# Accumulating DMAs for three weight-block sums, and a wider fast-product block, in a two-stage float32 kernel

## The edit

- NP, the number of plain columns, goes from 96 to 64, and the block width NH from 464 to 480. For each plain pair of matmuls of `plain` the columns go from 480 + 240 to 416 + 208 (the adapter and router take 144 of either part).
- The signs are moved so that the sums of base blocks are all additions: T1 = r01 + r00, T2 = r11 + T1, T4 = r10 + T2, T3 = r11 + r01. S1 of y, the fourth block and two result updates (`take`) change sign for it.
- T1 stays on VectorE, now written where T2 will stand. T2, T3 and T4 are no longer made by VectorE: GpSimd issues three DMAs that add into SBUF. T2 and T3 read a block of the base matrix from HBM again; T4 reads T2 from SBUF. T2 is issued once T1 is split, T3 once r11 is split, and T4 once T2 has landed.
- `t2_lo` on VectorE, in element 1 behind chunk 0, waits for T4's landing, since it overwrites the T2 that T4 reads.

```diff
-    NP = 96
+    NP = 64
     NH = (D - NP) // 2
@@ scalar, element(1) and before it
-                        act.wait_ge(t_done, 3)
+                        act.wait_ge(t4_in, 16)
                         nc.scalar.copy(st_hi[:, :, T4, :], st_raw[:, :, T4, :]).then_inc(t4_hi_done, 1)
...
-                    act.wait_ge(t_done, 4)
+                    act.wait_ge(t3_in, 16)
                     nc.scalar.copy(st_hi[:, :, T3, :], st_raw[:, :, T3, :]).then_inc(t3_hi_done, 1)
...
-            act.wait_ge(t_done, 1)
-            nc.scalar.copy(st_hi[:, :, T1, :], hi_raw[:, :, T2, :]).then_inc(t1_hi_done, 1)
+            act.wait_ge(t1_done, 1)
+            nc.scalar.copy(st_hi[:, :, T1, :], st_raw[:, :, T2, :]).then_inc(t1_hi_done, 1)
...
-            act.wait_ge(t_done, 2)
-            act.wait_ge(t_lo_done, 1)
+            act.wait_ge(t2_in, 16)
             nc.scalar.copy(st_hi[:, :, T2, :], st_raw[:, :, T2, :]).then_inc(t2_hi_done, 1)
@@ vector
-                nc.vector.tensor_tensor(s1, y10, y11, ALU.add).then_inc(s1_done, 1)
+                nc.vector.tensor_tensor(s1, y10, y11, ALU.subtract).then_inc(s1_done, 1)
...
+            def take(t, cols, ps):
+                return nc.vector.tensor_tensor(res[:, t, cols], res[:, t, cols], ps, ALU.subtract)
...
-                add(0, N2, x_ps[:, AT1]).then_inc(x_added, 1)
+                take(0, N2, x_ps[:, AT1]).then_inc(x_added, 1)
...
-                nc.vector.tensor_tensor(r_t1, r01, r00, ALU.subtract).then_inc(t_done, 1)
-
-            def block_sum_2():
-                dve.wait_ge(r11_in, 16)
-                dve.wait_ge(t_done, 1)
-                nc.vector.tensor_tensor(r_t2, r11, r_t1, ALU.subtract).then_inc(t_done, 1)
-
-            def block_sum_4():
-                dve.wait_ge(blocks_lo_done, 2)
-                dve.wait_ge(t_done, 2)
-                nc.vector.tensor_tensor(r10, r10, r_t2, ALU.subtract).then_inc(t_done, 1)
-
-            def block_sum_3():
-                dve.wait_ge(blocks_lo_done, 3)
-                nc.vector.tensor_tensor(r11, r11, r01, ALU.subtract).then_inc(t_done, 1)
+                nc.vector.tensor_tensor(r_t1, r01, r00, ALU.add).then_inc(t1_done, 1)
...
             def t2_lo():
                 dve.wait_ge(t2_hi_done, 1)
-                dve.wait_ge(t_done, 3)
-                nc.vector.tensor_tensor(st_lo[:, :, T2, :], r_t2, st_hi[:, :, T2, :], ALU.subtract).then_inc(t_lo_done, 1)
+                dve.wait_ge(t4_in, 16)
+                nc.vector.tensor_tensor(st_lo[:, :, T2, :], st_raw[:, :, T2, :], st_hi[:, :, T2, :], ALU.subtract).then_inc(t_lo_done, 1)
@@ gpsimd
+            def add_block(dst, src, landed):
+                pool.dma_start(dst, src, accum_op=ALU.add).then_inc(landed, 16)
+
+            pool.wait_ge(t_lo_done, 1)
+            add_block(st_raw[:, :, T2, :], base_t[:, KH:KC, N2], t2_in)
+            pool.wait_ge(blocks_lo_done, 3)
+            add_block(st_raw[:, :, T3, :], base_t[:, 0:KH, N2], t3_in)
+            pool.wait_ge(t2_in, 16)
+            add_block(st_raw[:, :, T4, :], st_raw[:, :, T2, :], t4_in)
             pool.wait_ge(z_added, 1)
             pool.dma_start(out[0, 0:P, :], res[:, 0, :]).then_inc(stored_first[0], 16)
```

More of the change, by code:

```diff
@@ L192, in adaln_ffn_kernel @@
         blocks_lo_done = sem("blocks_lo_done")
-        t_done = sem("t_done")
+        t1_done = sem("t1_done")
+        t2_in = sem("t2_in")
+        t3_in = sem("t3_in")
+        t4_in = sem("t4_in")
         t1_hi_done = sem("t1_hi_done")
@@ L550, in fourth @@
                 dve.wait_ge(s_lo_done, b)
-                nc.vector.tensor_tensor(y_sum[:, 0:KH, P:T], y_hi[:, KH:KC, 0:P], s_hi[:, S2, :, :], ALU.subtract).then_inc(s4_part_done, 1)
-                nc.vector.tensor_tensor(s4_tmp[:, 0:KH, P:T], y_lo[:, KH:KC, 0:P], s_lo[:, S2, :, :], ALU.subtract).then_inc(s4_part_done, 1)
+                nc.vector.tensor_tensor(y_sum[:, 0:KH, P:T], y_hi[:, KH:KC, 0:P], s_hi[:, S2, :, :], ALU.add).then_inc(s4_part_done, 1)
+                nc.vector.tensor_tensor(s4_tmp[:, 0:KH, P:T], y_lo[:, KH:KC, 0:P], s_lo[:, S2, :, :], ALU.add).then_inc(s4_part_done, 1)
                 dve.wait_ge(s4_part_done, 2 * b)
@@ L652, in stage2 @@
                 dve.wait_ge(z_added, z_adds(b, 1))
-                add(1, N2, x_ps[:, AT1]).then_inc(x_added, 1)
+                take(1, N2, x_ps[:, AT1]).then_inc(x_added, 1)
                 if second:
@@ L700, in _ @@
             r10, r11 = st_raw[:, :, T4, :], st_raw[:, :, T3, :]
-            r_t1, r_t2 = hi_raw[:, :, T2, :], st_raw[:, :, T2, :]
+            r_t1 = st_raw[:, :, T2, :]
             def block_sum_1():
@@ L756, in element @@
                         add_bias(b, 0)
-                if second:
-                    block_sum_3()
-                else:
+                if not second:
                     add_bias(b, 1)
@@ L792, in _ @@
             dve.wait_ge(p1_done, 1)
-            add(0, N2, w_ps[:, AT1]).then_inc(p1_added, 1)
+            take(0, N2, w_ps[:, AT1]).then_inc(p1_added, 1)
             t1_lo()
@@ L796, in _ @@
             dve.wait_ge(p1_done, 2)
-            add(1, N2, x_ps[:, AT1]).then_inc(p1_added, 1)
+            take(1, N2, x_ps[:, AT1]).then_inc(p1_added, 1)
             routing_gates(0)
@@ L807, in _ @@
             make_x_lo(1)
-            block_sum_2()
             for c in (OC, OC + 1):
                 adapter_lo(0, c)
-            block_sum_4()
             dve.wait_ge(res_biased, 2)
```

## What the kernel has to compute

```python
def cond(x, weight, ids):                       # x (8, 256, 1024), weight (8, 1024, 1024)
    return einsum('bsi,boi->bso', x, weight[ids])

def ffn(x, base_W, base_b, router_W, router_b, A, B, expert_map):
    base_out = einsum('btd,od->bto', x, base_W) + base_b
    probs = softmax(einsum('btd,nd->btn', x, router_W) + router_b)      # n = 15
    topk_p, topk_i = top_k(probs, 8)
    onehot = (expert_map[topk_i][..., None] == arange(8))
    w = einsum('btk,btke->bte', topk_p, onehot)
    h = einsum('btd,erd->bter', x, A)                                   # r = 16
    return base_out + 2.0 * einsum('bter,eor->bto', h * w[..., None], B)

out = x + ffn(cond(x, weight, ids), base_W, base_b, router_W, router_b, A, B, expert_map)
```

## Baseline

| | |
|---|---|
| time, median of 3 runs | 404.79 us |
| the profiled execution, its time | 404.47 us |
| its span | 402.7 us |
| PE busy | 395.6 us (98%) |
| DVE (VectorE) busy | 306.3 us (76%) |
| ACT (ScalarE) busy | 157.0 us (39%) |
| POOL (GpSimd) busy | 2.0 us |
| granted TensorE clock | 0.999 |
| chain that ended last | PE 86%, DVE 8%, ACT 2%, DMA 2% |
| DMA moved | 64.71 MB, mean 161 GB/s |

### Profiler output for the unedited kernel

One profiled execution on the slowest core, in us unless ns is written; L12 is line 12 of the kernel. 1 busy time (PEld: TensorE's weight loads), 2 busy tenths in 40 slices (PEclk: granted clock), 3 DMA queues, 4 the chain that ended last, 5 costly groups with the idle time before them and its releaser, 6 DMA issues.

```text
span 402.7 us, 5975 instructions
## 1 busy us (share of the span) xinstructions
PE 395.6 (98%) x2102; PEld 348.9 (87%) x2102; DVE 306.3 (76%) x564; ACT 157.0 (39%) x223; POOL 2.0 (0%) x10
## 2 busy tenths in 40 slices
PE   6999999999999999999999999999999999999996
PEld 6888888888888888889888888888888898888885
DVE  2669999879978985688748896589856899468763
ACT  3658342663136421564025530265304642144300
POOL 0000001000000000000000000000000000000000
PEclk9999999999999999999999999999999999999999
DMA  7999106840268305573066520775026830464002
GB/s 287 396 392 399 48 0 208 278 144 0 104 221 300 105 0 174 190 260 104 0 208 226 213 81 0 260 256 200 13 68 245 292 125 0 138 225 161 2 0 104
DMA packets 25693, 64.71 MB, mean 161 GB/s; under 512 B 3410, under 2 KB 12626, under 8 KB 25682
## 3 DMA queue, kind: packets, MB, share of 16 engines
q1 hardware_dynamic: 25106, 62.47, 43.6%
q10 hardware_dynamic: 288, 1.05, 0.8%
q0 software_dynamic: 288, 1.05, 0.7%
HBM read 56.18 MB, written 8.39 MB: 160 GB/s over the span
## 4 chain that ended last, share of the span: by engine, by line
PE 86%; DVE 8%; ACT 2%; DMA 2%; issue 1%; SPq 0%; DVEq 0%
PE y_ps L836 26%; PE y_ps L838 13%; PE pl_ps L861 6%; PE x_ps L872 6%; PE x_ps L871 6%; PE x_ps L873 6%; PE s_ps L871 5%; PE s_ps L872 5%; PE s_ps L873 5%; PE pl_ps L862 3%; PE y_ps L849 2%; DMA w_raw<-in_wT 1%; DVE w_lo L509 1%; DVE res L618 1%; PE s_ps L886 1%; PE s_ps L888 1%
## 5 line engine op out<-in xcount | busy, mean ns | idle before, releaser
L836 PE MATMUL y_ps<-x_split,w_hi 128*128 128x512 f32 x496 | 173.4, 393 | 0.5 <-DVE y_sum L527 0.5
L838 PE MATMUL y_ps<-x_split,w_lo 128*128 128x256 f32 x496 | 138.9, 280 | 0.0
L836 PEld LDWEIGHTS y_ps<-x_split,w_hi 128*128 128x128 f32 x496 | 92.8, 187 | 22.0 <-DVE w_lo L509 1.1
L838 PEld LDWEIGHTS y_ps<-x_split,w_lo 128*128 128x128 f32 x496 | 93.7, 189 | 0.4
L385 ACT CAST w_hi<-w_raw 128x1024 fp32r<-128x1024 f32 x58 | 60.8, 1050 | 77.2 <-DMA w_raw<-in_wT 77.1
L509 DVE TENSOR_TENSOR w_lo<-w_raw,w_hi 128x1024 fp32r<-128x1024 f32 x58 | 70.9, 1224 | 19.5 <-ACT w_hi L385 17.9
L377 ACT COPY y_sum<-y_ps 128x256 f32<-128x256 f32 x62 | 23.0, 371 | 59.6 <-PE y_ps L838 59.6
L861 PE MATMUL pl_ps<-pl_split,y_hi 128*128 128x480 f32 x128 | 42.7, 383 | 0.0
L618 DVE TENSOR_TENSOR res<-x_ps,res 128x464 f32<-128x464 f32 (+1 forms) x30 | 19.5, 651 | 27.2 <-PE x_ps L888 15.1
L527 DVE TENSOR_TENSOR y_sum<-y_ps,y_sum 128x256 f32<-128x256 f32 x62 | 26.0, 420 | 15.2 <-ACT y_sum L377 15.0
L862 PE MATMUL pl_ps<-pl_split,y_lo 128*128 128x240 f32 x128 | 34.9, 273 | 0.0
(11 more groups left out here) (111 smaller groups left out, 536.2 us busy)
## 6 DMA issues: line engine op xcount, KB each, us to landing
w_raw<-in_wT SPq DMA_DIRECT2D x60, 512.0 KB, 3.6
res<-in_x SPq DMA_DIRECT2D x16, 512.0 KB, 4.7
x_raw<-in_xT SPq DMA_DIRECT2D x14, 512.0 KB, 4.8
out<-res SPq DMA_DIRECT2D x13, 512.0 KB, 3.1
early_raw<-in_wT SPq DMA_DIRECT2D x4, 512.0 KB, 9.1
hi_raw<-in_base_t SPq DMA_DIRECT2D x2, 928.0 KB, 9.7
st_raw<-in_base_t SPq DMA_DIRECT2D x2, 928.0 KB, 10.8
x_raw<-in_xT ACTq DMA_DIRECT2D x2, 512.0 KB, 4.4
```

What stands on the lines that cost most here:

```text
L836: nc.tensor.matmul(y_ps[:, c % 2, :], w_hi[:, s, k, :], x_split[:, k, :, :].rearrange("p s t -> p (s t)"), start=(k == 0), stop=False)
L838: mm = nc.tensor.matmul(y_ps[:, c % 2, 0:T], w_lo[:, s, k, :], x_split[:, k, 0, :], start=False, stop=(k == KC - 1))
```

## Forecast, written ahead of the run

The prediction took TensorE to bound the kernel. Stalls -0.85 us, T3's sum -0.2, columns -0.6 and transfers beside TensorE +0.2 summed to -1.45 us, giving 403.4 us, with a range of 402.4 to 406.0.

## On the chip

Run time went up by 0.66%.

The changed kernel takes 406.66 us, the median of 6 runs (405.93 to 409.25), against 404.38 us for the kernel before, the median of 6 runs (403.48 to 404.97). The ratio is 1.0066 with a 95% interval of 1.0038 to 1.0094: slower by 0.7%. The profiled execution after is the fastest of its six, 405.93 us with a span of 404.1 us; before it was 404.47 us with 402.7 us. The traces therefore have 1.4 of the 2.3 us to account for.

The account below looks back on a forecast made before the run.

Parts of the forecast that it names:

- TensorE bounds the kernel: Whole kernel: TensorE sets the time, starting one stage 1 pair of matmuls each 0.35 us at full clock.
- the two stalls at the start of element 1: Start of element 1: TensorE's two waits for VectorE's splits and sums would go, worth 0.85 us.
- T3's sum: Later in element 1: taking this block sum off VectorE would perhaps save 0.2 us more.
- the chain of accumulating DMAs: T1 split at about 43.7 us, then T2's and T4's DMAs: 6 to 8 us each, T4 landed by 60 us.
- The way to the other side that the forecast thought strongest: Accumulating DMAs take 13 us or more, T4 lands at 75 us or later, TensorE stalls about 8 us: 411 us; slower, chance 0.20.
- the columns would give 0.6 us back: Plain pairs and products, elements 1 to 7: 192 fewer columns an element, 1,344 in seven, at 0.46 ns each: 0.6 us saved.
- element 0 comes out even: Element 0: the new column widths would neither save nor cost time there.
- contention: Transfers running beside TensorE: a cost of 0.2 us set against the savings.

## Review

### Why the prediction was wrong

The prediction said 403.4 us, faster than before. The kernel became slower by 0.7%, 406.66 us against 404.38 us. The cause is the new column widths: with them alone, and nothing else of the change, the kernel took 407.55 us against 403.93 us for the kernel before beside it, and with the DMAs and signs alone it took 403.59 us against the same 403.93 us.

**That TensorE bounds the kernel: right.** In a steady element (from element 3 on) the trace shows no wait of TensorE before or after. For that reason a few ns on each of its matmuls count in full.

**That the two stalls at the start of element 1 would go: right.** They were 0.85 us before. After the change TensorE's starts run through the place at 0.35 us. The 0.2 us forecast for T3's sum was undersized: a wait at about 102 us, some 0.3 to 0.4 us, is gone too; that T3's sum made it wasn't tested alone. Element 1 takes 1.53 us less, more than the two together, and part of that was not forecast: its stage 1 ran at 346.7 ns a pair throughout after the change and mostly at 353 ns before, which is 0.5 us, while the new widths cost some 0.2 us in its stage 2.

**That the chain of accumulating DMAs would be in time: right, but with less room than was thought.** The forecast took 6 to 8 us for each addition of 960 KB and T4 by 60 us. They took 9.3 to 9.5 us, and T4 landed at about 62.5 us. The forecast priced them from a store of 512 KB, 4.7 us; two plain loads of 928 KB early in the kernel before had taken 9.7 us, which was the nearer row. VectorE came to its wait at about 64 us, 1.5 us after the landing. The forecast had TensorE feel it only after some 66 us; no run tested that point. The way to the other side that the forecast thought strongest, an addition of 13 us or more with TensorE stalled behind it, did not happen. The kernel ended on the slower side by another way.

**That the columns would give 0.6 us back: wrong, and this is the step that failed.** The forecast counted columns: 1,536 fewer in the plain pairs and 1,344 more in the products of each element, times 0.46 ns, so 0.09 us less an element and 0.6 us in seven. Measured, a steady element grew by 0.59 us, from 48.10 to 48.69 us, in three parts:

- The products were sized right: 84 matmuls went from 211.2 to 219.0 ns, 7.8 ns for 16 columns, where 7.4 was forecast. That is +0.65 us.
- The plain pairs were sized wrong. The forecast took 44 ns off each of 16 pairs, 0.71 us. They went from 329.9 to 300.0 ns, 30 ns, and gave 0.48 us. The narrower matmul gave its columns back at the forecast rate: from 240 to 208 columns, 109.9 to 95.2 ns. The wider one did not: 64 columns fewer took only 15.2 ns off, 220.0 to 204.8 ns, half the rate.
- Stage 1 was taken as untouched. Its 64 pairs have the same columns and operands, but went from 346.7 to 353.1 ns, +0.41 us an element. This is the largest part of the miss.

The products and plain pairs together are +0.17 us and stage 1 +0.41 us, 0.58 of the 0.59 us. That the widths bring both in the steady elements is shown and not only argued, with one trace of each kernel. With the widths alone the steady element was 48.68 us; with the DMAs alone 48.10 us. With the changed kernel's products cut to 464 columns it fell to 47.57 us, 0.70 us by the products and 0.41 us by stage 1, which was at 346.7 ns again. With 480 column products beside the old plain pairs it was 48.65 to 48.69 us, all of the rise by the products, with stage 1 at 346.7 ns. So in a steady element the slower pace of stage 1 came only with both new widths, in all four such kernels and in none of the four others. Why is open, and the widths aren't the whole of it. In element 1, behind element 0's different stage 2, the changed kernel ran at 346.7 ns, and the kernel with the DMAs alone, which has the old widths, at 353.2 ns. Stage 1 kept to these two paces in all traces; it could change from one to the other at a wait of TensorE, as at 69.5 us before the change, and once it changed with no wait. One more matmul of 64 or of 160 columns ahead of stage 1 left the steady elements at 353 to 354 ns. The buffers' places alone don't do it: the kernel with narrowed products has them where the changed kernel does.

**That element 0 comes out even: wrong by a little.** It took 0.29 us more, as its 96 matmuls of the products grew by 0.75 us in sum and its 16 plain pairs gave back 0.48 us.

**The sum.** The forecast was -0.85 us of stalls, -0.2 us for T3's sum, -0.6 us of columns and +0.2 us of contention, together -1.45 us from 404.79 us (403.3 us, put as 403.4). The contention did not show: from 45 to 60 us the products' matmuls stepped at 218.5 ns beside the DMAs and at 218.6 ns with the widths alone. In the profiled executions, counted from the start of element 1 to the last matmul's start, the widths alone added 3.6 us (342.0 against 338.5 us), and the DMAs on top of them took 1.8 us off (340.2 us). The sign was lost in the term of the columns. The range reached to 406.0 us, and the median lies 0.7 us beyond it. The profiled execution was at 405.93 us, the fastest of six; where the slower ones lost more isn't known, since only that one was profiled.

The Trainium skill's page "TensorE: Matmul & The Clock Gate", in the section "Wait — 56ns, not 53.3ns?", has back-to-back matmuls start N / 2.4 GHz + about 2.5 ns apart at the full clock. By it an element's 192 fewer columns would save 0.08 us, an estimate. The traces of this kernel, at the full granted clock, disagree: a 512 column matmul with the weights loaded anew for each was followed after 230 ns or, in the slower pace, 236 ns, against the 216 ns of the rule, and a 416 column one after 205 ns against 176 ns. The measurement decides: what lies above N / 2.4 GHz went from 8.5 ns (208 columns) to 31.5 ns (416 columns), and for 512 columns it was 17 ns in the one pace and 23 ns in the other.

The Trainium skill's page "DMA: Bandwidth & Descriptors", in "SWDGE vs HWDGE vs iDMA", ties an accumulating DMA to GpSimd's queue. This kernel issues its three there, and the trace shows 1.3 to 1.5 us of GpSimd for each; no run issued one from another engine.

### What to carry to other kernels

When the engine that bounds a kernel never waits, price a change of tile widths from the measured steps between starts of each width, and where no row has the new width, don't let the total of columns alone decide the sign: here 192 columns fewer an element made it 0.59 us longer. Compare the length of a whole steady element, start to start, before and after, and also the parts that weren't changed. Taking work off a helper engine is worth only the stalls it ends: three sums of 2.08 us each, gone from VectorE, were worth 1.1 to 1.8 us from element 1 on by the traces, and by the medians at the old widths 0.3 us, which isn't clear of noise.

### What the runs showed of the hardware that was not expected

- The same sequence of 64 pairs of matmuls, same columns and operands, at a granted clock of 1.0, runs at one of two paces, 346.7 or 353 ns a pair, and mostly keeps it through a stage and from one steady element to the next. The slower one repeats every three pairs, at about 349, 350 and 361 ns. Two kernels with the same instructions up to there ran element 0's stage 1 at different paces.
- Narrowing the wider matmul of a plain pair from 480 to 416 columns took 15.2 ns off its step, while narrowing the other from 240 to 208 took 14.7 ns off.
- A DMA that adds 960 KB into SBUF landed 9.5 us after its issue from HBM and 9.3 us from SBUF, and TensorE's steps beside it are no longer for it: from 45 to 60 us the products' matmuls of 480 columns step at 218.5 ns with these DMAs and at 218.6 ns with the widths alone, those of 464 columns at 211.0 and 210.9 ns.
